# Row reordered: first moments' root on ScalarE with a Newton step, second-level squares ahead of the second normalisation, polynomial 1024 wide and interleaved

### Which function is being tuned?

```
h = ln_c(x)                                   # x: 16 batches, 128 rows, 128 columns, 128 channels (64 re, 64 im)
fg, ig = sigmoid(h @ Wf + bf + 2), sigmoid(h @ Wi + bi)
delta = 0.1 * softplus(h @ Wd + bd)
A, B = fft2(pad(taps_A)), fft2(pad(taps_B))   # one complex number for each row, column and channel
A = A * 0.95 * sigmoid(|A|) / |A|
inp = delta * ig * (B * h)                    # complex product by channel
state = 0
for _ in range(16): state = fg * (A * state) + inp
x1 = x + state
t = x1 + rnn(ln_t(x1))                        # 128 channels in, 128 out; batch norm, then a sigmoid recurrence over 16384 tokens
```

### What does the change do?

ScalarE computes the first root as exp(-0.5 ln var) and its square; VectorE adds one Newton step, and the resulting shift stands before b_cross instead of between the two gains. GpSimd's first power is gone. The second moments' variance is finished before a_straight, and its shift stands behind fah 0 and 1. ScalarE does the three squares of trace2 and det2 before the second normalisation, and the trace4 square between its halves. VectorE's polynomial operations are 1024 wide instead of two of 512, in another order; fah 2 and 3 stand before b4 instead of behind dk2. The inverse magnitude stands between the gains. All gates are read before the scalar coefficient. The diff is cut.

```diff
-    (["trace2"], [0, 1]), (["fah"], [0, 1]), (["trace4"], [0, 1]), (["n4"], [0, 1]), (["e1"], [ALL]), (["e2"], [0, 1]),
-    (["b4"], [0, 1]), (["k2"], [0, 1]), (["dk2"], [0, 1]), (["fah"], [2, 3]), (["b4e2"], [ALL]), (["n2"], [ALL]),
-    (["b2"], [0, 1]), (["k1"], [0, 1]), (["dk1"], [0, 1]), (["b2e1"], [0, 1]), (["b1"], [0, 1]),
+    (["trace2"], [ALL]), (["fah"], [0, 1]), (["e1"], [ALL]), (["trace4"], [ALL]), (["e2"], [ALL]), (["n4"], [ALL]), (["fah"], [2, 3]),
+    (["b4"], [ALL]), (["k2", "b4e2", "dk2", "b2"], [ALL]), (["n2"], [ALL]), (["k1", "b2e1", "dk1", "b1"], [ALL]),
     (["matrix_part"], [0, 1]), (["scalar_part"], [0, 1]),
 ) for name, part in ((n, p) for p in parts for n in names)]
 
-SQUARES = ["trace1_sq", "det2", "trace1_half_sq", "trace2_sq", "det4", "trace2_half_sq", "trace4_half_sq", "scalar_coef"]
+SQUARES = ["trace1_sq", "det2", "trace1_half_sq", "trace2_sq", "trace2_half_sq", "det4", "trace4_half_sq", "scalar_coef"]
...
-                    if has_next(r):
-                        pool.wait_ge(var1_ready, r + 2)
-                        TT(rstd1[:, :], moment[0][5][:, :], minus_half[:, :], ALU.pow).then_inc(root1_ready, 1)
...
-                        for h in range(2):
-                            if after in ("trace1", "det1"):
-                                act.wait_ge(traces, 2 * r + (1 if after == "trace1" else 2))
-                            else:
-                                act.wait_ge(chain, chain_at(r, after, h))
-                            nc.scalar.activation(halves(dst, h), halves(src, h), ACT.Square, bias=bias).then_inc(squares, 1)
+                        if after in ("trace1", "det1"):
+                            act.wait_ge(traces, 2 * r + (1 if after == "trace1" else 2))
+                        else:
+                            act.wait_ge(chain, chain_at(r, after, ALL))
+                        nc.scalar.activation(dst[:, :, :], src[:, :, :], ACT.Square, bias=bias).then_inc(squares, 1)
...
                     between()
+                    if has_next(r):
+                        act.wait_ge(var1_ready, r + 2)
+                        nc.scalar.activation(log_var[:, :], moment[0][5][:, :], ACT.Ln).then_inc(log_done, 1)
+                        act.wait_ge(log_done, r + 2)
+                        nc.scalar.activation(guess[:, :], log_var[:, :], ACT.Exp, scale=-0.5).then_inc(guess_done, 1)
+                        act.wait_ge(guess_done, r + 2)
+                        nc.scalar.activation(guess_var_sq[:, :], guess[:, :], ACT.Square).then_inc(guess_ready, 1)
                     mag_root()
                     if has_next(r):
                         act.wait_ge(norm1_ready, r + 2)
...
+                    if has_chain(r):
+                        square("trace2_sq", TR4, TR2, "trace2")
+                        square("trace2_half_sq", HS2, TR2, "trace2", 0.5)
+                        square("det4", DT4, DT2, "trace2")
                     if has_last(r):
                         act.wait_ge(norm2_ready, r)
                         if from_row(r, 2):
                             act.wait_ge(gram_added, 2 * (r - 1))
                         lnx(0)
                     if has_chain(r):
-                        square("trace2_sq", TR4, TR2, "trace2")
-                        square("det4", DT4, DT2, "trace2")
-                        square("trace2_half_sq", HS2, TR2, "trace2", 0.5)
+                        square("trace4_half_sq", HS4, TR4, "trace4", 0.5)
                     if has_last(r):
                         lnx(HB)
-                    if has_chain(r):
-                        square("trace4_half_sq", HS4, TR4, "trace4", 0.5)
-                    gates(0, 9)
+                    gates(0, UNITS)
                     if has_chain(r):
                         for h in range(2):
                             act.wait_ge(n_sums, 2 * r + h + 1)
...
-                        v.wait_ge(coef_raw, r + 2)
-                        STT(mag2[:, :], msq[:, 0:H], SPECTRAL_EPS, msq[:, H:2 * H], A, A).then_inc(mag2_ready, 1)
...
                         at("b_straight", lambda h: TT(full(PA, h), full(XN, h), cf2(4, True, NB), M))
+                    if has_next(r):
+                        v.wait_ge(guess_ready, r + 2)
+                        v.wait_ge(var1_ready, r + 2)
+                        STT(newton[:, :], moment[0][5][:, :], -0.5, guess_var_sq[:, :], M, M).then_inc(norm1_step, 1)
+                        v.wait_ge(coef_raw, r + 2)
+                        STT(mag2[:, :], msq[:, 0:H], SPECTRAL_EPS, msq[:, H:2 * H], A, A).then_inc(mag2_ready, 1)
+                        v.wait_ge(norm1_step, base1 + 6)
+                        STT(rstd1[:, :], newton[:, :], 1.5, guess[:, :], A, M).then_inc(norm1_step, 1)
+                        v.wait_ge(norm1_step, base1 + NORM1_STEPS)
+                        norm_shift(0, rstd1, nmr1, norm1_ready)
+                    if has_chain(r):
                         at("b_cross", lambda h: TT(full(PBuf, h), crossed(XN, h), cf2(5, False, NB), M))
...
+                        v.wait_ge(coef_step, base_c + 1)
+                        STT(inv_mag[:, :], mag_newton[:, :], 1.5, mag_guess[:, :], A, M).then_inc(coef_step, 1)
+                    if has_chain(r):
+                        at("gain", lambda h: STT(full(IG, h), full(SP, h), 0.1, full(IG, h), M, M), [1], needs="softplus")
...
                         norm_sums(1, stats2, norm2_step, base2)
+                        norm_parts(1, norm2_step, base2, LN2_EPS)
+                        norm_var(1, norm2_step, base2, var2_ready)
...
                     if has_chain(r):
-                        at("trace2", lambda h: STT(pair(TR2, h), pair(DT1, h), -2.0, pair(TR2, h), M, A), square="det2")
+                        at("trace2", lambda h: STT(TR2[:, :, :], DT1[:, :, :], -2.0, TR2[:, :, :], M, A), square="det2")
+                        at("fah", fah, [0, 1], sums=ah_sums)
                     if has_last(r):
-                        norm_shift(1, rstd2, nmr2, norm2_step, base2, root2_ready, r, norm2_ready)
-                    if has_chain(r):
-                        at("fah", fah, [0, 1], sums=ah_sums)
-                        at("trace4", lambda h: STT(pair(TR4, h), pair(DT2, h), -2.0, pair(TR4, h), M, A), square="trace2_sq")
-                        at("n4", lambda h: STT(pair(NN, h), pair(TR4, h), 1.0, pair(DT4, h), A, M), needs="trace4", square="det4")
+                        v.wait_ge(root2_ready, r)
+                        norm_shift(1, rstd2, nmr2, norm2_ready)
+                    if has_chain(r):
+                        at("e1", lambda h: STT(HS1[:, :, :], HS1[:, :, :], -0.25, DT1[:, :, :], A, S), square="trace1_half_sq")
+                        at("trace4", lambda h: STT(TR4[:, :, :], DT2[:, :, :], -2.0, TR4[:, :, :], M, A), square="trace2_sq")
+                        at("e2", lambda h: STT(HS2[:, :, :], HS2[:, :, :], -0.25, DT2[:, :, :], A, S), square="trace2_half_sq")
+                        at("n4", lambda h: STT(NN[:, :, :], TR4[:, :, :], 1.0, DT4[:, :, :], A, M), needs="trace4", square="det4")
                     if has_next(r):
                         v.wait_ge(mag_sig, r + 2)
                         v.wait_ge(coef_step, base_c + 4)
                         STT(scale[:, :], inv_mag_eps[:, :], -SPECTRAL_RADIUS, sig[:, :], M, M).then_inc(coef_step, 1)
                     if has_chain(r):
-                        at("e1", lambda h: STT(pair(HS1, h), pair(HS1, h), -0.25, pair(DT1, h), A, S), square="trace1_half_sq")
+                        at("fah", fah, [2, 3], sums=ah_sums)
                     if has_next(r):
                         v.wait_ge(coef_step, base_c + 5)
                         TT(q_next[:, 0:3:2, :], raw[:, :].rearrange("p (k c) -> p k c", k=2), scale[:, :].unsqueeze(1).broadcast_to([P, 2, H]),
                            M).then_inc(coef_step, 1)
                     if has_chain(r):
-                        at("e2", lambda h: STT(pair(HS2, h), pair(HS2, h), -0.25, pair(DT2, h), A, S), square="trace2_half_sq")
+                        at("b4", lambda h: STT(HS4[:, :, :], HS4[:, :, :], 0.75, DT4[:, :, :], A, S), square="trace4_half_sq")
...
-                        at("b4", lambda h: STT(pair(HS4, h), pair(HS4, h), 0.75, pair(DT4, h), A, S), square="trace4_half_sq")
+                        at("k2", lambda h: STT(KK[:, :, :], TR2[:, :, :], 1.0, HS4[:, :, :], A, M), needs="b4")
                     if has_next(r):
                         v.wait_ge(coef_step, base_c + 8)
                         TT(q_next[:, 3, :], msq[:, 0:H], msq[:, H:2 * H], A).then_inc(coef_ready, 1)
                     if not has_chain(r):
                         return
...
+                    at("b4e2", lambda h: TT(HS4[:, :, :], HS4[:, :, :], HS2[:, :, :], M))
+                    at("dk2", lambda h: TT(KK[:, :, :], KK[:, :, :], DT2[:, :, :], M), needs="k2")
+                    at("b2", lambda h: STT(HS2[:, :, :], HS4[:, :, :], 1.0, NN[:, :, :], A, S), needs="b4e2")
```

(68 more changed lines are left out.)

### Where does the old version spend its time?

One profiled execution on the slowest core, in us unless ns is written; L12 is line 12 of the kernel. 1 busy time (PEld: TensorE's weight loads), 2 busy tenths in 40 slices (PEclk: granted clock), 3 DMA queues, 4 the chain that ended last, 5 costly groups with the idle time before them and its releaser, 6 DMA issues. The chain is left out here.

```text
span 8915.2 us, 123291 instructions
## 1 busy us (share of the span) xinstructions
PE 6369.7 (71%) x32270; PEld 4512.0 (51%) x32270; DVE 7570.3 (85%) x16231; ACT 5824.3 (65%) x12020; POOL 2768.6 (31%) x1285
## 2 busy tenths in 40 slices
PE   6676666667666666666666666666666666999998
PEld 4444444444444444444444444444444445888887
DVE  7999999999899999899899899999999995666665
ACT  6666666666666666666666667666666663555554
POOL 3333333333333333333333333333333331000000
PEclk8888888888888888888888888888888887999999
DMA  2333333333333333333333332333333324888887
GB/s 66 74 74 78 73 78 78 77 71 74 74 76 74 78 78 78 70 73 76 76 75 77 78 77 70 73 77 75 76 77 78 75 65 106 202 196 199 203 196 160
DMA packets 975107, 831.00 MB, mean 93 GB/s; under 512 B 76368, under 2 KB 892496, under 8 KB 958032
## 3 DMA queue, kind: packets, MB, share of 16 engines
q1 hardware_dynamic: 900688, 554.81, 23.1%
q0 software_dynamic: 73728, 268.47, 16.0%
HBM read 284.13 MB, written 270.53 MB: 62 GB/s over the span
## 5 line engine op out<-in xcount | busy, mean ns | idle before, releaser
L267 PE MATMUL ps_add<-prod_a,ident 128*128 128x512 f32 x2048 | 1268.9, 705 | 1804.0 <-DVE prod_b L671 1699.2
L318 PEld LDWEIGHTS ps_gate<-gate_w,xn_t 128*128 128x128 f32 x12288 | 1455.5, 197 | 61.2 <-issue 61.2
L474 ACT ACTIVATE xn<-x_row,nmr_x,rstd_x 128x128 f32<-128x128 f32 x2048 | 826.8, 482 | 1004.4 <-DVE nmr_x L636 1004.4
L318 PE MATMUL ps_gate<-gate_w,xn_t 128*128 128x128 f32 x12288 | 1471.3, 279 | 0.0
L267 PEld LDWEIGHTS ps_add<-prod_a,ident 128*128 128x128 f32 x2048 | 386.5, 221 | 2111.6 <-DVE prod_b L671 1672.2
L375 POOL DMA_DIRECT2D x_row<-prod_a x256 | 227.6, 892 | 3282.1 <-DVE prod_a L759 3250.9
L267 PE MATMUL ps_add<-prod_b,ident 128*128 128x512 f32 x2048 | 1163.9, 653 | 0.0
L482 ACT ACTIVATE ln_x<-x_row,nmr_x,rstd_x 128x128 f32<-128x128 f32 x2048 | 814.0, 480 | 308.3 <-DVE nmr_x L636 308.3
L304 PE MATMUL ps_gram<-ln_x 128*128 128x129 f32 x4096 | 614.5, 311 | 412.6 <-ACT ln_x L482 412.6
L304 PEld LDWEIGHTS ps_gram<-ln_x 128*128 128x128 f32 x4096 | 559.6, 219 | 623.7 <-ACT ln_x L482 623.7
L1101 ACT ACTIVATE y_t<-ps_z,vec 128x256 f32<-128x256 f32 x1056 | 500.4, 474 | 458.5 <-PE ps_z L1035 458.4
(11 more groups left out here) (146 smaller groups left out, 15124.4 us busy)
## 6 DMA issues: line engine op xcount, KB each, us to landing
x_block<-x_dram SPq DMA_DIRECT2D x264, 512.0 KB, 5.8
x_row<-in_x_dram SPq DMA_DIRECT2D x256, 512.0 KB, 5.3
x_row<-prod_a POOLq DMA_DIRECT2D x256, 512.0 KB, 5.4
x_row<-inp_vec POOLq DMA_DIRECT2D x256, 512.0 KB, 4.9
x_dram<-x_row SPq DMA_DIRECT2D x128, 1024.0 KB, 3.9
out_dram<-out_half SPq DMA_DIRECT2D x1024, 128.0 KB, 3.1
dft_row<-in_dft_dram SPq DMA_DIRECT2D x128, 64.0 KB, 5.1
norm_block<-norm_dram SPq DMA_DIRECT2D x132, 16.0 KB, 3.9
```

The lines of the kernel that those rows point to most:

```text
L267: last = nc.tensor.matmul(psA[bank][:, :, :], ident[:, :], four(t, g), start=t is terms[0], stop=t is terms[-1])
L318: last = nc.tensor.matmul(psG[:, u % 4, b * C:(b + 1) * C], XNT[:, 4 * g + b, :], wg[:, k * C:(k + 1) * C], start=True, stop=True)
L474: last = nc.scalar.activation(XN[:, b, :], x_of(m, 1)[:, b, :], ACT.Identity, bias=nmr1[:, b:b + 1], scale=rstd1[:, b:b + 1])
```

### How fast was the old version?

| | before |
|---|---|
| median of three runs | 8915.09 us (8912.98 to 8916.06) |
| profiled execution | 8917.02 us, span 8915.2 us |
| VectorE busy | 7570.3 us (85%) |
| TensorE matmul busy | 6369.7 us (71%) |
| ScalarE busy | 5824.3 us (65%) |
| GpSimd busy | 2768.6 us (31%) |
| mean granted TensorE clock | 0.876 |

### What did the forecast say?

VectorE was taken to bound the row loop: 7.7 us a row removed less 4.0 added, plus the second root's 0.3, gave 3.9 us, or 500 us over 128 rows: 8415 us, between 8290 and 8580.

### What happened to the run time?

Run time went up by 4.7%.

| | before | after |
|---|---|---|
| median of three runs | 8915.09 us | 9342.86 us (9311.24 to 9347.53) |
| ratio | 1 | 1.047, interval 1.0435 to 1.0506 |
| profiled execution | 8917.02 us, span 8915.2 us | span 9345.3 us |
| VectorE busy | 7570.3 us | 7746.5 us |
| ScalarE busy | 5824.3 us | 5868.0 us |

The change made the kernel 427.8 us slower, 3.34 us for each of the 128 rows. VectorE runs 1280 instructions fewer (14951 against 16231) and yet is busy 176 us longer. So something made its instructions longer, and something else made it wait.

The account below looks back on a forecast made before the run.

Parts of the forecast that it names:

- The three old waits: VectorE's waits for trace4's square, coef_raw and a third square: 2.7, 1.7 and 0.7 us a row, all to vanish.
- The inverse magnitude: VectorE's 64 wide operation, 2.04 us against about 0.2 for its neighbours; moved before GpSimd's determinant, giving back 1.8 us.
- Single operations 1024 wide: On VectorE, twelve pairs of 512-wide operations become single ones, saving 0.07 us each, 0.8 us a row.
- fah 3 would wait 3.3 us: VectorE reaches fah 3 after about 6.6 us of work; TensorE's fourth ah sum comes 9.9 us after trace2.
- The 7.0 us from the start of the normalisation to the end of the sum: Time read before the change, from the second normalisation's first half to the fourth ah sum's end on TensorE.
- The strongest way to end slower: VectorE's work hides none of the 9.9 us: 10.6 us added against 7.7 removed, 9285 us; slower had chance 0.04.
- the 9.9 us before fah 3: From trace2 to the fourth ah sum's end: 7.0 us plus about 2.9 us for three squares going ahead.
- the second root's wait: A small wait for the second root, 0.3 us a row, said to go too.
- the Newton step and its dependences: Added cost: Newton step and its dependent small operations, 0.4 us; two new dependences without an operation in between, 0.3 us.

### Why was the prediction wrong?

The forecast was 8415 us, 500 us faster; the kernel took 9342.86 us, 428 slower. Main cause: the new order put two delays on VectorE's path, one sized too small and one not seen. The first is the wait at fah 3, the last of VectorE's four multiplications of a TensorE sum by the forget gate: 4.7 us a row. With that sum moved ahead of the gram matmuls on TensorE the wait vanished and the changed kernel took 8823.67 us, 519 less, and with fah 2 and 3 alone put back behind dk2 on VectorE, where they had been, it took 8759.16, 584 less. The second is the scalar part of the polynomial (the multiplication by the scalar coefficient that ends a row), held by GpSimd's product and sum of the forget gates for 3.6 us a row; with these cut to a sixteenth it took 8991.07 us, 352 less. With the moved sum and the cut together it took 8414.44, and with the moved sum and GpSimd's full work held back until the scalar part was done 8575.79.

What the prediction said, step by step:

- The three old waits, 5.1 us a row, would vanish: right. None is left in the trace.
- The inverse magnitude, a 64 wide operation held up by GpSimd, would give back 1.8 us: right in itself, 2040 to 217 ns. But this held time had covered another. The multiplication inp 3 needs a TensorE sum that stands in the queue behind one that can only start after inp 0, and it ended 4.9 us after the start of inp 0 in one row of either kernel (4028.00 to 4032.86 before, 4002.54 to 4007.42 after). VectorE did its 1.8 us of standing still just in between, so before there was no wait at inp 3; now there is one of 1.5 us (180.2 us over 123 rows). The net gain was about 0.3 us. The step that failed is counting a removed stall as time without asking what it had hidden. This is read from the timelines; no run isolates it.
- Single operations 1024 wide would save 0.8 us: the durations bear it out, 1219 ns against 2 x 644 by busy time. Their other side was left out. The last sum on TensorE used to start with the first half of dk1 and now waits for the whole, so it starts 1.1 us before the matrix part instead of 2.9, and VectorE waits 1.1 us a row for a half of the scalar coefficient (138.7 / 123). That wait also needs a lower clock on TensorE: in the 18 rows whose last four sums took 3.7 us together it was zero, and in the others they took 5.2 to 5.4 us.
- fah 3 would wait 3.3 us: the mechanism was right (three squares, then half a normalisation, the gram half and the sum), the size was not. The 7.0 us from the start of the normalisation to the end of the sum was read where TensorE ran at full clock. In 29 of 122 rows of the changed kernel it still did, the way took 7.0 us and the wait was 3.4 us, as forecast. In the other 93 the granted clock fell, to 0.50 in one row, where the way took 10.0 us (4017.82 to 4027.83), and the wait was 4.7 to 6.4 us. The mean wait is 4.7 us, so the clock, for which the sum had no term, costs some 1.3 us a row here.
- There was no term at all for GpSimd and VectorE keeping each other out: this is the step that was missing. The prediction noted that the inverse magnitude's record ended with GpSimd's determinant, took it for a thing of that one operation, and did not ask which other operation the new order would bring up against GpSimd's work. The scalar part now meets the product and loses: 3.6 us a row. In most rows one of its halves is late for its coefficient, but lateness is not the whole cause: in 18 of 123 rows nothing was late, its second half began 0.1 us ahead of the product, and it was held for 5.0 us; before, it began mostly 0.18 us ahead and was never held. In 106 of the 123 rows it ended 1.1 us after GpSimd's sum whether it had waited for the coefficient or not, so the 1.1 and the 3.6 us are one loss of 4.7 rather than two.
- The strongest way to end slower was said to be that VectorE's work hides nothing of the 9.9 us before fah 3, with 9285 us. The time came out near that number, but not by that way: more than half of the 9.9 us was hidden, and the rest of the loss came from the scalar part and from inp 3. The nearness is luck.

The account by rows: 8.0 us removed (5.1 of waits, 0.3 of the second root's wait, 1.8, 0.8), and 4.7 + 1.5 + 1.1 + 3.6 = 10.9 added, and some 0.4 for the Newton step and its dependences, taken over from the forecast and not measured apart. That is 3.3 us a row more; 427.8 / 128 is 3.34 measured. (In the forecast's own sum 3.7 and 0.3 make 4.0 and not 3.9, which changes the time by 13 us.)

The Trainium skill has the rule that was missed, in SBUF — State Buffer, section "Who interferes with whom": a VectorE instruction with two SBUF inputs takes its second input through a read interface that it shares with GpSimd, the pair is taken for a whole instruction, and the one that issues first shuts the other out. The traces agree in the main: VectorE's statistics (one SBUF input) ran beside GpSimd at 3.19 us for 16, the second half of the scalar part (two) took 4.61 us instead of 1.22, and before the change it was GpSimd's product that took 3.26 us instead of 2.35. Three things go beyond that rule or against it. In 106 of 123 rows the held operation waited for both of GpSimd's operations that followed each other, and in 17 for the running one alone. The recorded starts do not tell who wins: with 0.1 us of lead VectorE was held in 18 rows of the changed kernel and not held in the last five of before. And GpSimd's power of 128 x 16 did not shut VectorE out: before the change it took 4.8 us, and b_cross, with two SBUF inputs, began during it in 127 rows and took 2.31 us, against 2.29 in the changed kernel, where no power runs beside it.

The part of the granted clock is read from the rows of the trace and not isolated by a run; why the clock fell in 93 rows and held in 29 after the same idle time stays open. What makes the scalar part lose in the rows where it is not late is open too: GpSimd's product begins 3.52 us after the start of the matrix part instead of 3.59, but in the last five rows of before it began at 3.50, with the second half 0.1 us ahead, and VectorE was not held. What the runs show is that starting GpSimd after the scalar part gives most of the time back.

### What carries over to other kernels?

Before moving a consumer earlier, follow its producer's queue, not only its data: an operation behind another engine's unrelated work is ready when that work is. Before counting a stall as a gain, ask which wait it hides. And when two engines take turns at something, do not leave the order to chance: with a lead of 0.1 us it came out both ways here, and losing cost several microseconds. With GpSimd's two tensor operations held by a semaphore until VectorE's scalar part was done, and the sum moved ahead of the gram, the same change ran in 8575.79 us, 3.8% under the kernel before.

### What did the runs show of the hardware?

- A VectorE operation held by GpSimd counts as busy and shows no idle time or releaser. The sign is a mean that differs from that of equal shapes: 3025 ns against 1222, 2040 against 217, and 5.24 us for a 128 x 16 addition in one row.
- A VectorE operation held by two GpSimd operations one behind the other (2.66 and 2.65 us) mostly went on only after the second: in 106 of 123 rows of the changed kernel. In 17 rows, and in 54 of 122 with fah 2 and 3 put back, it got in between.
- GpSimd's power of 128 x 16 (4.8 us) did not hold VectorE's two-input operations beside it: 2.31 us for 2048 columns against 2.29 alone.
- After 3.07 us without work TensorE's granted clock was 0.50, and the same sixteen gram matmuls took 3.81 us instead of 2.05; one row later, after 3.06 us, it was 1.00 and they took 2.05.
